# LSTM phase of a four-layer graph network: the returns one unit later in the turn, and the outputs in eight transfers of one batch per lane and turn

## The edit

With the units of a turn numbered (k, l) = (0,0), (0,1), (1,0), (1,1), (2,0), (2,1), the four returns of the turn before stood behind units 1 to 4 and stand behind units 2 to 5, on TensorE and on VectorE. The stores of a lane were 16 transfers of 8 partitions (32 KB); they are 8 transfers of 16 partitions, one batch each (64 KB). The pieces of 512 bytes remain.

```diff
 # TensorE
                     of_window(i, k, l)
-                    if i and u:
-                        half, lane = UNITS[u - 1]
+                    if i and u > 1:
+                        half, lane = UNITS[u - 2]
                         returned(i - 1, half, lane)
                 for k in range(2, K):
                     for l in range(LLANES):
                         of_window(i, k, l)
-                        if i and k == 2 and l == 0:
-                            returned(i - 1, 1, 1)
+                        if i and k == 2:
+                            returned(i - 1, 1, l)
 # VectorE
                     outer(i, k, l, (lambda: cell(i, *UNITS[u + 1])) if u + 1 < len(UNITS) else None)
-                    if i and u:
-                        half, lane = UNITS[u - 1]
+                    if i and u > 1:
+                        half, lane = UNITS[u - 2]
                         returned(i - 1, half, lane)
                 for k in range(2, K):
                     for l in range(LLANES):
                         cell(i, k, l)
                         outer(i, k, l)
-                        if i and k == 2 and l == 0:
-                            returned(i - 1, 1, 1)
+                        if i and k == 2:
+                            returned(i - 1, 1, l)
 # SyncE
                     sp.wait_ge(res, part_of(i, 1, l))
-                    for t in range(NB):
-                        sp.dma_start(out[i * (LLANES * LB) + l * LB:i * (LLANES * LB) + (l + 1) * LB, t:P:NB, :],
-                                     xr[i % 2][t * LB:(t + 1) * LB, l * W:(l + 1) * W].rearrange("b (j d) -> b j d", d=P)).then_inc(stored, 16)
+                    for b in range(LB):
+                        sp.dma_start(out[i * (LLANES * LB) + l * LB + b, :, :].rearrange("(j t) d -> t j d", t=NB),
+                                     xr[i % 2][b:P:LB, l * W:(l + 1) * W].rearrange("t (j d) -> t j d", d=P)).then_inc(stored, 16)
                 if i + 2 < LTURNS:
-                    sp.wait_ge(stored, 16 * NB * LLANES * (i + 1))
+                    sp.wait_ge(stored, 16 * LB * LLANES * (i + 1))
                     load(i + 2)
-            sp.wait_ge(stored, 16 * NB * LLANES * LTURNS)
+            sp.wait_ge(stored, 16 * LB * LLANES * LTURNS)
```

## The computation

```python
def _lstm_last(Wih, Whh, bih, bhh, xs):          # xs: windows x steps x 128
    def step(carry, x_t):
        h, c = carry
        g = x_t @ Wih.T + h @ Whh.T + bias
        i, f, gg, o = jnp.split(g, 4, axis=-1)
        c = sigmoid(f) * c + sigmoid(i) * tanh(gg)
        h = sigmoid(o) * tanh(c)
        return ((h, c), None)
...
for p in range(1, MAX_SKIP + 1):
    nw = Tv // p
    wins = h[:, :nw * p, :].reshape(Bv * nw, p, Hd)
    last = _lstm_last(Wih[p-1], Whh[p-1], bih[p-1], bhh[p-1], wins)
    h = h.at[:, jnp.arange(nw) * p + (p - 1), :].set(last.reshape(Bv, nw, Hd))
return h
...
x = x + _L3_gnn_ref(...)                         # the residual; x is the output
```

## Baseline

| | before |
|---|---|
| time, median of 3 (range) | 2124.47 us (2123.39 to 2129.48) |
| profiled execution: its own time, its span | 2122.59 us, 2120.8 us |
| TensorE matmul busy | 1788.9 us, 84% |
| TensorE weight load busy | 1401.7 us, 66% |
| VectorE busy | 1662.3 us, 78% |
| ScalarE busy | 1218.7 us, 57% |
| mean granted TensorE clock | 0.827 of full speed |
| stores of the output | 256 of 32 KB |

### Its profile

One profiled execution on the slowest core, in us unless ns is written; L12 is line 12 of the kernel. 1 busy time (PEld: TensorE's weight loads), 2 busy tenths in 40 slices (PEclk: granted clock), 3 DMA queues, 4 the chain that ended last, 5 costly groups with the idle time before them and its releaser, 6 DMA issues. The chain is left out here.

```text
span 2120.8 us, 36004 instructions
## 1 busy us (share of the span) xinstructions
PE 1788.9 (84%) x9123; PEld 1401.7 (66%) x9135; DVE 1662.3 (78%) x6975; ACT 1218.7 (57%) x2962; POOL 121.9 (6%) x343
## 2 busy tenths in 40 slices
PE   3688899988857873699979999996898889889884
PEld 2576677766633331466657888885788778878874
DVE  5899999999998987777786666664787887787773
ACT  1155555555536764477745666665666666666662
POOL 0001110111000000100011211200000000000000
PEclk7555555555559997799999999998899999999996
DMA  4200000000000000000001112111001110110111
GB/s 109 72 1 0 0 0 0 0 0 0 0 1 1 1 1 1 1 3 8 5 4 21 20 29 60 20 29 26 35 10 32 41 18 24 40 41 6 36 21 21
DMA packets 48381, 39.02 MB, mean 18 GB/s; under 512 B 6365, under 2 KB 41886, under 8 KB 48030
## 3 DMA queue, kind: packets, MB, share of 16 engines
q1 hardware_dynamic: 48286, 37.89, 8.5%
HBM read 20.57 MB, written 17.30 MB: 18 GB/s over the span
## 5 line engine op out<-in xcount | busy, mean ns | idle before, releaser
L1837 ACT ACTIVATE x<-ls_gates,ls_lbias 128x256 f32<-128x256 f32 (+2 forms) x624 | 304.5, 564 | 71.3 <-PE ls_gates L1799 44.6
L1766 PE MATMUL ls_gates<-ls_Xhi,ls_Wih_hi 128*128 128x256 f32 (+2 forms) x624 | 212.0, 352 | 55.4 <-DVE ls_Xhi L1936 45.4
L1766 PE MATMUL ls_gates<-ls_Xhi,ls_Wih_lo 128*128 128x256 f32 (+2 forms) x624 | 207.6, 345 | 0.0
L644 ACT ACTIVATE eig_mu<-eig_pS,tiny 128x1 f32<-128x1 f32 x126 | 32.9, 261 | 243.2 <-PE eig_pS L711 243.2
L1766 PEld LDWEIGHTS ls_gates<-ls_Xhi,ls_Wih_hi 128*128 128x128 f32 x624 | 126.9, 203 | 68.6 <-DVE ls_Xhi L1936 49.8
L1883 ACT ACTIVATE x<-x 128x512 f32<-128x512 f32 (+2 forms) x144 | 70.2, 488 | 127.6 <-DVEq L1922 127.6
L1766 PE MATMUL ls_gates<-ls_Xlo,ls_Wih_hi 128*128 128x256 f32 (+2 forms) x624 | 141.2, 345 | 2.3 <-DVE ls_Xlo L1941 2.0
L718 PE MATMUL eig_pP<-IAQ,eig_u 128*128 128x128 f32 x252 | 97.1, 486 | 43.7 <-DVE eig_u L495 41.8
L1559 ACT ACTIVATE g_lane<-g_B 128x512 f32<-128x512 f32 x128 | 76.4, 597 | 98.6 <-PE g_B L1641 44.1
L1766 PEld LDWEIGHTS ls_gates<-ls_Xhi,ls_Wih_lo 128*128 128x128 f32 x624 | 127.0, 204 | 8.0
L718 PEld LDWEIGHTS eig_pP<-IAQ,eig_u 128*128 128x128 f32 x252 | 61.0, 301 | 101.0 <-DVE eig_u L495 101.0
(11 more groups left out here) (491 smaller groups left out, 4903.6 us busy)
## 6 DMA issues: line engine op xcount, KB each, us to landing
rest<-x SPq DMA_DIRECT2D x128, 64.0 KB, 2.4
x<-rest SPq DMA_DIRECT2D x8, 1024.0 KB, 4.9
out<-x SPq DMA_DIRECT2D x256, 32.0 KB
x<-in_Wih SPq DMA_DIRECT2D x1, 1024.0 KB, 4.8
x<-in_Whh SPq DMA_DIRECT2D x1, 1024.0 KB, 6.6
scratch<-g_lane SPq DMA_DIRECT2D x32, 16.0 KB
L_W<-in_L_W SPq DMA_DIRECT2D x2, 128.0 KB
g_sm_s<-scratch SPq DMA_DIRECT2D x1, 256.0 KB, 2.6
```

The source lines that it names most:

```text
L1766: return nc.tensor.matmul(G[l][:, q, 0:n].rearrange("p (w b) -> p w b", b=LB), Wx[w][:, w0 + q * P:w0 + (q + 1) * P], view(X(i, l, part), ...
L1837: return nc.scalar.activation(g[l][GATE[q]][:, 0:n], G[l][:, GATE[q], 0:n], ACT.Tanh if q == "g" else ACT.Sigmoid, bias=bias[:, (skip - 1) ...
```

## Timing with the edit

Run time stayed within half a per cent, up by 0.46%.

| | before | after |
|---|---|---|
| time, median of 6 (range) | 2124.88 us (2123.39 to 2129.48) | 2135.43 us (2132.93 to 2138.46) |
| ratio, 95% interval | | 1.0046 (1.0035 to 1.0058) |
| profiled execution: its own time, its span | 2122.59 us, 2120.8 us | 2138.46 us, 2136.8 us |
| TensorE matmul busy | 1788.9 us | 1809.5 us |
| VectorE busy, ScalarE busy | 1662.3 us, 1218.7 us | 1663.8 us, 1219.4 us |

The change made the kernel 10.6 us slower. The stores gave 13.6 us in the profiled execution, and the eight turns took back about twice that, 27.0 us. Another 2.9 us of its span lie ahead of the phase, which the change doesn't touch: the first hidden state starts at 1495.5 us against 1492.5.

The account below looks back on a forecast made before the run. The prediction took store issues to bound the tail, and TensorE and VectorE in alternation to bound each turn. It summed 2124.5 - 11.8 (tail) + 12.4 (turns) to about 2125 us, 8 times in 10 between 2115 and 2132.

Parts of the forecast that it names:

- The tail: After the last add only store issues remain; 16 instead of 32 at 0.74 us each were to save 11.8 us.
- The wait for the third add: At step (3,0), eight of twelve matmuls were to wait for VectorE's later add, ending near 2033.85 and not 2032.10.
- The other wait of 1.8 us: TensorE's stop of 1.83 us before the third return, for VectorE's first add; the later returns were to remove it.
- so I expect 1.8 us more in each of seven turns, 12.4 us: The delay at step (3,0) was to pass whole into each turn, as TensorE worked on without a gap.
- The way to the other side: At (3,0), early TensorE arrival or cell slack halves the new wait: turns give 6 us, time 2119 us.
- Its second half: The case without any new wait at (3,0), the tail keeping its gain: 2113 us.
- stores at half the pace: In the tail, stores of one batch running at half the pace would give no gain: 2137 us.

## Looking back

### Why the prediction was wrong

A turn's steps are named (k, l), as in the code: k is the step of the plan, from 0 to 10, and l the lane. The returns clear the f region of a lane's PSUM tile, which step (3, l) is the next to write.

**The tail: right in mechanism, a little too small.** It was forecast that an issue doesn't grow with its bytes, so that half as many issues at 0.74 us save 11.8 us, although the forecast had seen the 64 KB form issued in 0.6 us. They took 0.64 us each: the instruction for a transfer from 16 partitions took 600 ns and that for one from 8 took 697 ns. From the last add to the end the span went from 24.0 to 10.4 us, 13.6 us less, and with the new stores alone the kernel took 2109.8 us where the kernel before took 2124.7.

The Trainium skill, page "DMA: Bandwidth & Descriptors", section "Why a DMA increments its semaphore by 16 and not by 1", states that a transfer issued from SyncE is split over as many engines, up to 16, as divide the slowest dimension on both sides, and that the issuer itself writes the rest of the 16 increments. By that rule the 8-partition stores used 8 engines and the issuer had extra work, and the new ones use 16 and leave it none. The issue times agree in direction (697 and 600 ns), and so does the rate (44 and 103 GB/s behind the last add). The trace agrees in count as well: besides its pieces of 512 bytes, a transfer of the last stores had 8 small packets before and has 16 after, one for each engine by the page; no row names the engines themselves.

**The wait for the third add: right, 1.9 us for the 1.8 forecast** (1.75 by the forecast's own times, 2033.85 - 2032.10). It was forecast that the add which clears the f region, now behind the hidden state of (2,0), would stop step (3,0) after four of its twelve matmuls in every one of seven turns. TensorE stood 1.34 us there in each of these turns, 9.4 us in seven, and the hidden state of (3,0) came 1.9 us later in the turn than before, 13.2 us in all. With the two adds moved between the cell and the hidden state the wait was gone, and the kernel took 2111.1 us and not 2135.4. And with TensorE's long gaps filled with extra matmuls, once in the changed kernel and once with the early returns, the one turn in which neither had any stretch at the low clock was 1.9 us longer with the later returns. The other wait of 1.8 us, the one before the third return, did go as forecast, but 1.2 and 0.5 us of waiting at step (2,0) took its place.

**The step that failed: "so I expect 1.8 us more in each of seven turns, 12.4 us".** It took the delay of a step for the cost of the turn, with every matmul behind it as long as before. They weren't. In both kernels TensorE stands 3.3 us (3.0 in turn 7) before step (4,1) and 2.1 us before (7,1), and around the end of these gaps its granted clock falls from 2.4 to 1.2 GHz for a while: for 3.4 or 6.8 us in a turn before, for 10.2 us in every turn after. That cost another 10.5 us in seven turns, so a turn lost 3.4 us on average and seven lost 23.7; the forecast had no term for the clock. When both gaps were filled with extra matmuls, the clock stayed at 2.4 GHz from turn 1 on, the wait for the add remained as it was, and the changed kernel fell from 2135.4 to 2111.7 us. The low clock had been visible beforehand. Just behind the first gap of turn 7, the windows of the kernel before show a granted clock (third number from the end) of 0.61 and 0.54:

```profile
2046.00:2048.00 2.00, 1.86 (x8) 1.68 (x7) 1.39 (x4) 1.22 (x3) 0.00 (x0) 0.61 0.28 43
2048.00:2050.00 2.00, 2.00 (x10) 2.00 (x9) 1.36 (x4) 1.12 (x3) 0.00 (x0) 0.54 0.31 52
```

And its turns 1 to 6 alternate: those with two low stretches take 75.5 to 75.8 us, those with one 74.3 us.

The Trainium skill, page "TensorE: Matmul & The Clock Gate", section "HAM oscillation — how this bites in real kernels", describes a matmul kernel that waits between bursts and resumes each burst at half clock, so that the cold time is paid again in every pass. These turns show the same, once or twice per pass before and for longer after, with one difference: behind the first gap the kernel before resumed at full clock, which fell 0.2 to 1.4 us later, and only the changed kernel resumed at half clock. The page's case waits for transfers, this one for VectorE.

**The main cause of the measured outcome** is therefore the later adds on VectorE: with the stores of before put back, the returns alone took 2148.4 us against 2124.7, 23.7 us slower, of which 13.2 us are the stop at (3,0) and the rest the longer time at the low clock. Against it stand the 13.6 us of the tail, or 14.9 us by the whole times with the new stores alone; the differences, 10.1 and 8.9 us, are as close to the 10.6 us measured as the changed kernel's own scatter of 5.5 us lets one say.

**The way to the other side** that was named, a wait of half the cost or of none, did not come about. The slack that it needed was not there: the chain of waits runs from the hidden state of (2,0) through the add into the eight matmuls. Its second half, no new wait and 2113 us, is what the kernel with the moved adds shows, 2111.1 us. The other one, stores at half the pace, is refuted by their pace, which doubled.

**What stays open:** why a delay of 1.9 us turns the first low stretch from 3.4 into 6.8 us and makes the second one come in every turn. The runs show that it does, with or without the new stores, and that the stretches depend on how the gaps lie, not only on how long they are: the gap before (4,1) is as long in both kernels. They also show that the long stretch goes with an earlier fall: where the clock fell 0.9 to 1.2 us before TensorE resumed, it stayed low for 6.8 us, and where it fell 0.2 to 1.4 us after, for 3.4; why is not shown. The 3.3 us that the changed kernel's profiled execution lost in turn 0, which has neither returns nor stores, also came with a low stretch of 6.8 us for 3.4, and with the later returns alone they were absent, so the change is not their cause; they may be part of the scatter of 5.5 us between its times. By how much each of the two gaps contributes wasn't tried apart.

### What to carry to other kernels

Work that is put off in one engine's order is only free if nobody waits for its result sooner than before: look for the next writer of the buffer that it clears, and put the work into the idle slot just ahead (here the wait for tanh), not behind the step that follows. When a loop's engines alternate and TensorE has gaps of some microseconds, a delay of 1.9 us can cost 3.4, because the time at half clock grows with it; read the granted clock by short windows before a sum is trusted, and look whether passes of a loop alternate in length. In a tail that consists of issues, count the issues: with pieces of the same size, half as many of twice the bytes took less than half the time.

### What the runs showed of the hardware that was not expected

- The granted clock fell at gaps of TensorE of 3.0 to 3.3 and of 2.1 us, and with these filled and the returns early, behind a gap of 1.8 us at the start of the turn in six turns of seven. In the changed kernel filled, where TensorE never stood longer than 1.4 us in turns 1 to 7, it did not fall in them, nor in turn 0, behind a gap of 2.8 us. So the length of a gap alone did not decide.
- Filling the gaps with 18 useless matmuls a turn made the changed kernel 23.7 us faster and the kernel with the early returns 6.2 us faster (2109.8 to 2103.6 us).
- A transfer of 64 KB from 16 partitions was issued in 600 ns and one of 32 KB from 8 partitions in 697 ns, with the same pieces of 512 bytes, and moved 103 GB/s against 44; it had 16 small packets besides its pieces, against 8.
